# A new order of the slots in the cross-attention pipeline: scores, maxima, values and key preparation, with a ring of four probability buffers

## The chip, the cores and the metric

The kernel runs on one core of a Trainium2 chip. The metric is the time of one execution in microseconds of device time; the kernel before was run three times on the chip, and the median is what counts.

## The reference

The reference runs four layers in a row on `x` (16 batches, 56 rows, 128 features), with a context `ctx` of 16 x 1500 x 128 and a condition vector per batch. Layer 0 is a single-head attention over the context followed by a gated mixture of three experts. Layers 1 to 3 each contain a **cross-attention over the 1500 context rows with 16 heads of 8 features**; layers 2 and 3 also have a self-attention over the 56 rows and a feed-forward block. Cut to what matters, a cross-attention is:

```
kv     = norm_or_not(ctx) @ Wkv + bkv          # 1500 keys and values per batch
scores = q @ k^T / sqrt(8)                     # per batch and head: 56 x 1500
out    = softmax(scores) @ v                   # 56 x 8 per head
x      = x + out @ Wp + bp
```

The three cross-attentions take most of the time, and the change touches them alone (all of `cross(layer)` on each engine, and SP's part for layers 1 to 3).

## The kernel before

All engines run their own hand-written instruction stream and meet through semaphores; nothing is reordered by a scheduler. In a cross-attention a batch is worked on in **12 slots** `c = 0..11`, one for each chunk of 125 context rows. Three batches are in work at once: the `batch` itself, whose scores, exponentials and values are computed; the `following` batch, whose row maxima are computed; and the batch `behind` that, whose context is transposed and turned into keys and values. `pipeline` runs `attend` once per batch: two batches written out, a loop of six passes with two batches each, and four batches written out.

The pieces of a slot, and their short names in this text:

- **S(c)**, `scores` on TensorE (L1142): eight matmuls into a ring of three half banks (`SC_RING = 3`). Before it writes a half that is still in use it waits for ScalarE's exponential of the chunk before (`exp_done`). S(0) also waits until both parts of the shift row of this batch have been copied (`shift_done` from VectorE, `shift_done1` from ScalarE).
- **exp(c)**, ScalarE (L795): two activations, one per half, into `probs[c % RING]`.
- **V(c)**, `values` on TensorE (L1114): 16 matmul records of one chunk's probabilities with the values, accumulated in bank 6. It waits for both halves of exp(c). They are issued two chunks at a time.
- **U(u)**, `unit` on TensorE (L1087), 24 per batch: one matmul of 500 columns into a ring of three banks (`MX_RING = 3`), and VectorE's maximum over it (L1552). U(u) waits for VectorE's maximum of u - 3. `MAXES[c]` says how many are issued in slot c.
- **shift** (L1103): eight small matmuls that turn the negated maxima of the following batch into rows. They write bank 3, which U(0) of the next batch writes too, so U(0) waits for both copies of the shift rows.
- **misc**, nine steps per batch for the batch behind: T0 to T2 (transpose a third of the context), K0 to K2 (keys), Vm0 to Vm2 (values; written V in `MISC`). All nine write **one bank, bank 7**: each waits until the one before has been copied out. A T or a Vm is copied by ScalarE (L720, L729). A K is first read by ScalarE (`k_hi`, L725), and then by VectorE (`k_lo`, L1460), which needs `k_hi`. `SLOT_MISC` gives the slot of each: `(False, k)` is step k of `behind`, `(True, 8)` is Vm2 of `following`.
- **join_pair** (L1130), once for two batches, in the even batch (p = 0) at `PAIR_SLOT`: it writes bank 7 too, waits for K1's copies, and VectorE's `divide` (L1586) reads it; K2 waits for that (`attn_out`).
- **finish** (L1574): VectorE reads bank 6 after V(11); V(0) of the next batch waits for it.
- **SP** issues the DMAs of a batch in one queue: `load` (context of batch b + 4, waits for T2), `k_out` t (k_hi and k_lo of a third to DRAM), `k_in` t (six DMAs that bring it back stacked as `k_st`; waits for `k_out` t to land), `q_scores` and `q_max` (the stacked queries for S and for U).

In the kernel before, a slot of TensorE is S(c), then `MAXES[c]` units, then in odd slots from 3 on V(c - 3) and V(c - 2), then the join, then the misc step. At the batch's end stand shift, V(10) and V(11).

## Time and profile before

| | |
|---|---|
| median of three runs | 2058.93 us (2052.45 to 2065.33) |
| the profiled execution: its own time | 2058.93 us |
| its span, first to last instruction | 2057.1 us |
| mean granted TensorE clock | 0.872 of full speed |
| TensorE matmul busy | 1695.6 us (82%) |
| VectorE busy | 1235.9 us (60%) |
| ScalarE busy | 1009.7 us (49%) |

How to read it: the busy shares are means over stages that differ. From their first batch to the start of their last, the three cross-attentions run from 407 to 811 us, 1008 to 1389 us and 1604 to 1989 us. There TensorE's matmuls are busy for some nine tenths of the time, and what counts is each stretch in which it waits, and who ended that wait. Of the 48 batches of the three layers, 45 have a following batch, and in these the slots are full. In the steady stretch a pair of batches repeats within some tenths of a microsecond: an odd one of 23.6 us and an even one of about 27.3 us that holds the join.

### The profile page before, as it was taken

To read this page: it belongs to the slowest core of one execution; us is meant where nothing else is said; L and a number is where in the kernel's file an instruction comes from. 1 tells how busy PE (TensorE), PEld (TensorE's weight loads), DVE (VectorE), ACT (ScalarE), POOL (GpSimd) and SP (SyncE) were. 2 spreads that over 40 slices of the span, in tenths; PEclk is the share of its full clock that TensorE was granted. 3 is DMA by queue.
4 is the path that set the end of the run, shared out by engine and by line. 5 is a ranking of instruction groups with operands and counts; after the bars stand their busy time and mean duration, and the time that the engine had idled before them with its cause. 6 is when DMAs were issued, how large, how long until landed. Compare 5 with 4: busy or idle time off the path is not lost.

```text
span 2057.1 us, 53938 instructions
## 1 busy us (share of the span) xinstructions
PE 1695.6 (82%) x20495; PEld 1053.3 (51%) x20495; DVE 1235.9 (60%) x2433; ACT 1009.7 (49%) x1911; POOL 424.9 (21%) x611
## 2 busy tenths in 40 slices
PE   4788777698888998786698999987785988999986
PEld 3455543365555655443355555665342555555554
DVE  5455443576675776265677777761454776777752
ACT  1243322175665666242366666663231565666652
POOL 7000124033232313135033444200230000000000
PEclk9799988599898998697699999986886899999986
DMA  5011122233343332040334444420041334343310
GB/s 174 31 69 67 45 50 56 55 100 108 105 116 88 112 99 71 1 94 12 79 112 114 118 120 114 109 83 1 5 101 33 91 102 114 113 113 114 97 42 9
DMA packets 178547, 166.47 MB, mean 81 GB/s; under 512 B 67551, under 2 KB 168099, under 8 KB 178403
## 3 DMA queue, kind: packets, MB, share of 16 engines
q1 hardware_dynamic: 176818, 163.35, 28.7%
q8 instruction: 106, 1.74, 0.4%
q10 hardware_dynamic: 1008, 1.05, 0.2%
q14 instruction: 39, 0.31, 0.0%
q0 software_dynamic: 576, 0.02, 0.0%
HBM read 114.46 MB, written 40.08 MB: 75 GB/s over the span
## 4 chain that ended last, share of the span: by engine, by line
PE 60%; DVE 15%; ACT 10%; issue 9%; DMA 3%; SPq 2%; POOL 1%; DVEq 0%; ACTq 0%; POOLq 0%
PE PS L1125 8%; PE PS L1022 8%; PE PS L1152 7%; PE PS L1016 7%; PE PS L862 6%; PE PS L1099 5%; DVE mx L1552 5%; PE PS L1011 3%; PE PS L941 3%; DVE k_lo L1460 2%; PE PS L1227 2%; ACT q_parts L795 2%; PE PS L959 2%; DMA k_dram<-k_lo 2%; ACT cxT L720 1%
## 5 line engine op out<-in xcount | busy, mean ns | idle before, releaser
L1552 DVE TENSOR_REDUCE mx<-PS 112x1 f32<-112x500 f32 x1152 | 722.7, 673 | 252.5 <-PE PS L1099 246.3
L795 ACT ACTIVATE q_parts<-PS 125x448 f32<-125x448 f32 x1152 | 563.0, 544 | 197.9 <-PE PS L1152 195.3
L585 POOL TENSOR_SCALAR cx<-cx,norm_b 125x128 f32<-125x128 f32 x384 | 304.3, 807 | 458.2 <-DMA cx<-in_ctx 351.1
L1099 PE MATMUL PS<-k_st,q_mx 50*112 50x500 f16 x1152 | 297.3, 418 | 58.4 <-issue 24.1
L1152 PE MATMUL PS<-q_st,k_st 50*125 50x112 f16 x4608 | 269.5, 240 | 54.5 <-ACT q_parts L795 20.8
L1152 PEld LDWEIGHTS PS<-q_st,k_st 50*125 50x125 f16 x4608 | 191.5, 144 | 238.1 <-ACT q_parts L795 135.3
L1125 PE MATMUL PS<-q_parts,v_sb 125*18 125x112 f32 x9216 | 311.6, 280 | 0.0
L1125 PEld LDWEIGHTS PS<-q_parts,v_sb 125*18 125x18 f32 x9216 | 230.8, 105 | 57.4 <-issue 41.2
L1099 PEld LDWEIGHTS PS<-k_st,q_mx 50*112 50x112 f16 x1152 | 101.7, 137 | 121.9 <-DVE mx L1552 64.9
L725 ACT ACTIVATE k_hi<-PS,vec 128x500 f16<-128x500 f32 x144 | 97.6, 678 | 116.9 <-PE PS L1016 116.9
L729 ACT ACTIVATE v_sb<-PS 125x512 f32<-125x512 f32 x144 | 87.3, 606 | 128.2 <-PE PS L1022 128.1
L1460 DVE SCALAR_TENSOR_TENSOR k_lo<-PS,vec,k_hi 128x500 f16<-128x500 f32 x144 | 105.1, 730 | 19.9 <-ACT k_hi L725 19.9
L1011 PE MATMUL PS<-ident,cx 125*128 125x125 f32 x576 | 98.1, 296 | 21.9 <-ACT cxT L717 11.4
L1011 PEld LDWEIGHTS PS<-ident,cx 125*128 125x128 f32 x576 | 63.2, 147 | 63.0 <-issue 26.1
L1571 DVE CAST q_st<-PS 2x448 f16<-2x448 f32 x48 | 29.4, 612 | 88.3 <-PE PS L1110 88.3
L1016 PE MATMUL PS<-cxT,L_xcond_Wkv 128*128 128x500 f32 x96 | 57.8, 686 | 22.3 <-DVE OALL L1592 11.7
L813 ACT ACTIVATE A<-A 56x896 f32<-56x896 f32 x32 | 30.4, 951 | 92.4 <-DVE A L1655 92.4
L1392 DVE TENSOR_REDUCE neg<-PS 56x1 f32<-56x1500 f32 x16 | 27.4, 1712 | 77.0 <-PE PS L941 77.0
L1227 PE MATMUL PS<-q_parts,A_first 128*56 128x448 f32 x128 | 69.7, 633 | 0.0
L720 ACT ACTIVATE cxT<-PS 128x500 f32<-128x500 f32 x96 | 57.1, 595 | 24.9 <-PE PS L1011 24.9
L1016 PE MATMUL PS<-cxT,L_xcond_W_kvc 128*128 128x500 f32 x96 | 54.8, 654 | 16.2 <-DVE OALL L1592 11.7
L544 POOL COPY A_first<-A 128x56 f32 (+1 forms) x32 | 7.4, 231 | 293.4 <-DVE A L1640 198.1
(266 smaller groups left out, 2028.6 us busy)
## 6 DMA issues: line engine op xcount, KB each, us to landing
k_st<-k_dram SPq DMA_DIRECT2D x864, 62.5 KB, 2.2
cx<-in_ctx SPq DMA_DIRECT2D x56, 750.0 KB
k_dram<-k_hi SPq DMA_DIRECT2D x144, 125.0 KB, 1.8
k_dram<-k_lo SPq DMA_DIRECT2D x144, 125.0 KB, 2.0
v_sb<-in_ctx SPq DMA_DIRECT2D x8, 750.0 KB
q_mx<-q_all SPq DMA_DIRECT2D x48, 99.8 KB
q_st<-q_all SPq DMA_DIRECT2D x48, 99.8 KB
q_all<-q_dram SPq DMA_DIRECT2D x18, 196.0 KB, 6.9
```

What stands on the lines that cost most here:

```text
L585: last = pool.tensor_scalar(cx[:, p, c, :], cx[:, p, c, :], norm_b[:, p, 0, c:c + 1], norm_b[:, p, 1, c:c + 1], ALU.subtract, ALU.mult)
L795: act.activation(probs[:, c % RING, u * HR:(u + 1) * HR], PS[0:KC, (2 * c + u) % SC_RING, 0:HR], ACT.Exp).then_inc(sem("exp_done"), 1)
L862: last = mm(dst[:, u, :], wt, r(u), start=(k == 0), stop=(k == len(rows) - 1))
L1011: last = pe.transpose(PS[:, bank, c * KC:(c + 1) * KC], cx[:, p, TC * t + c, :], ident[0:KC, 0:KC])
L1016: mm(PS[:, bank, 0:TK], cr["kw"], cxT[:, TK * t:TK * t + TK], start=True, stop=True)\
L1022: last = mm(PS[0:KC, bank, c * D:(c + 1) * D], cxT[:, k0:k0 + KC], cr["vw"], start=True, stop=True)
L1099: mm(PS[0:PW, MX_BANK + u % MX_RING, 0:TK], q_mx[64 * a:64 * a + ROWS, p, k, :], k_st[64 * a:64 * a + ROWS, p, k, TK * t:TK * t + TK], sta ...
L1125: last = mm(PS[32 * j:32 * j + VW, PV_BANK, k * PW:k * PW + PW], v_sb[:, p, c, r, :], probs[:, c % RING, r * PW:r * PW + PW], start=(c == ...
L1152: last = mm(PS[0:KC, (2 * c + a) % SC_RING, k * PW:k * PW + PW], k_st[64 * a:64 * a + ROWS, p, k, c * KC:(c + 1) * KC], q_st[64 * a:64 * a ...
L1227: last = mm(PS[0:T, 2 * p + u, 0:HR], q_b[:, p, :], km_b[:, p, NP * u:NP * u + NP, :].rearrange("p h t -> p (h t)"), start=True, stop=True)
L1460: dve.scalar_tensor_tensor(out=k_lo[:, cols], in0=PS[:, bank, 0:TK], scalar=cr["kb"], in1=k_hi[:, cols], op0=ALU.add, op1=ALU.subtract)\
L1552: dve.tensor_reduce(mx[:, r, t:t + 1], PS[0:PW, MX_BANK + u % MX_RING, 0:TK], AX.X, ALU.max)\
```

## The change

It rewrites the order of the slots on all four engines and of the DMAs on SP; what is computed stays the same.

- `RING` goes from 6 to 4 probability buffers; the tile's size stays within 4 * R.
- `SLOT_MISC`: K1, K2, Vm0, Vm1 move from slots 6, 8, 10, 11 to 5, 7, 8, 10. `MAXES` ends two slots earlier, `PAIR_SLOT` is 6 instead of 7, and `shift` is issued in slot 11 behind S(11).
- TensorE: V(c - 2), V(c - 1) stand in even slots from 2 on, behind the misc step; a third unit of a slot stands behind them. V(10) and V(11) move into slot 0 of the next batch. In slot 0, S(0) comes last, behind the units and Vm2.
- ScalarE: a slot's misc copy comes after the slot's exponentials instead of before those of the next slot, except Vm2's, which comes ahead of exp(0).
- VectorE: `finish` comes first in slot 0, and `k_low` and `divide` one slot earlier in its own count.
- SP: `k_out` 1 before `k_in` 0, `k_out` 2 before `k_in` 1, and `q_max` last instead of first.

```diff
-RING = 6
+RING = 4
-SLOT_MISC = {0: (True, 8), 1: (False, 0), 2: (False, 1), 3: (False, 2), 4: (False, 3), 6: (False, 4),
-             8: (False, 5), 10: (False, 6), 11: (False, 7)}
-MAXES = [2, 2, 2, 2, 2, 2, 2, 3, 2, 3, 2, 0]
-PAIR_SLOT = 7
+SLOT_MISC = {0: (True, 8), 1: (False, 0), 2: (False, 1), 3: (False, 2), 4: (False, 3), 5: (False, 4),
+             7: (False, 5), 8: (False, 6), 10: (False, 7)}
+MAXES = [2, 3, 2, 3, 2, 2, 3, 2, 3, 2, 0, 0]
+SHIFT_SLOT = 11
+PAIR_SLOT = 6
...
(SP, attend)
                     if behind:
-                        q_max(behind)
                         if not (isinstance(b, int) and b + 4 >= B):
                             load((b + 4, i + 2, p))
                         k_out(behind, 0)
+                        k_out(behind, 1)
                         k_in(behind, 0)
-                        k_out(behind, 1)
+                        k_out(behind, 2)
                         k_in(behind, 1)
-                        k_out(behind, 2)
+                        q_max(behind)
...
(ScalarE, attend)
-                        of_next, k = SLOT_MISC.get(c - 1, (False, None))
-                        if k is not None and (following if of_next else behind):
-                            misc(following if of_next else behind, k)
+                        if c == 0 and following:
+                            misc(following, SLOT_MISC[0][1])
                         ge(act, "pv_done", n - (RING - 1))
...
-                    if behind:
-                        misc(behind, SLOT_MISC[C - 1][1])
-                    if following:
-                        shift_rows(following)
+                        if c and c in SLOT_MISC and behind:
+                            misc(behind, SLOT_MISC[c][1])
+                        if following and c == SHIFT_SLOT:
+                            shift_rows(following)
...
(TensorE, attend)
                     for c in range(C):
-                        scores(batch, c)
-                        for t in range(u, u + MAXES[c]) if following else ():
+                        if c:
+                            scores(batch, c)
+                        elif before:
+                            values(before, C - 2)
+                            values(before, C - 1)
+                        tiles = list(range(u, u + MAXES[c])) if following else []
+                        u += MAXES[c]
+                        for t in tiles[:2]:
                             unit(following, t)
-                        u += MAXES[c]
-                        if c % 2 and c > 1:
-                            values(batch, c - 3)
-                            values(batch, c - 2)
                         if joins and c == PAIR_SLOT:
                             join_pair(i - 1, behind)
...
+                        if c and c % 2 == 0:
+                            values(batch, c - 2)
+                            values(batch, c - 1)
+                        for t in tiles[2:]:
+                            unit(following, t)
+                        if c == 0:
+                            scores(batch, c)
+                        if following and c == SHIFT_SLOT:
+                            shift(following)
...
(VectorE, attend)
                     for c in range(C):
+                        if c == 0 and not start:
+                            finish((b - 1, None, 1 - p))
                         tiles = list(range(u, u + MAXES[c])) if following else []
                         u += MAXES[c]
                         if tiles:
                             unit(following, tiles.pop(0))
...
-                        if p == 0 and not start and c == PAIR_SLOT + 1:
+                        if p == 0 and not start and c == PAIR_SLOT:
                             divide(i - 1)
-                        of_next, k = SLOT_MISC.get(c - 1, (True, None))
-                        if behind and not of_next:
-                            k_low(behind, k)
+                        if c in SLOT_MISC and not SLOT_MISC[c][0] and behind:
+                            k_low(behind, SLOT_MISC[c][1])
```

**Order, first place: TensorE at the seam of two batches** (an odd batch to the even one behind it, in the loop of layer 1). L1152 is S, L1125 V, L1099 U, L1022 Vm2, L1011 T0, L1110 shift. Before, the last values stand ahead of the loop's branch, and two units and Vm2 stand between S(0) and S(1):

```order
L1152 MATMUL PS<-q_st,k_st 125x112 [waits shift_done1,exp_done,shift_done,q_loaded0]
L1152 MATMUL PS<-q_st,k_st 125x112 x7
L1099 MATMUL PS<-k_st,q_mx 112x500 [waits k_stacked0,shift_done1,max_done,shift_done,q_mx_loaded1]
L1099 MATMUL PS<-k_st,q_mx 112x500 [waits max_done]
L1022 MATMUL PS<-L1_xcond_Wkv,cxT 125x128 [waits cxT_done,v_done]
L1022 MATMUL PS<-L1_xcond_Wkv,cxT 125x128 x3
L1152 MATMUL PS<-q_st,k_st 125x112 [waits exp_done]
L1152 MATMUL PS<-q_st,k_st 125x112 x7
```

After the change, from V(11) of the batch before on:

```order
L1125 MATMUL PS<-q_parts,v_sb 18x112 [waits exp_done]
L1125 MATMUL PS<-q_parts,v_sb 18x112 x7
L1099 MATMUL PS<-k_st,q_mx 112x500 [waits k_stacked0,shift_done1,max_done,shift_done,q_mx_loaded1]
L1099 MATMUL PS<-k_st,q_mx 112x500 [waits max_done]
L1022 MATMUL PS<-L1_xcond_Wkv,cxT 125x128 [waits cxT_done,v_done]
L1022 MATMUL PS<-L1_xcond_Wkv,cxT 125x128 x3
L1152 MATMUL PS<-q_st,k_st 125x112 [waits shift_done1,exp_done,shift_done,q_loaded0]
L1152 MATMUL PS<-q_st,k_st 125x112 x7
L1152 MATMUL PS<-q_st,k_st 125x112 [waits exp_done]
L1152 MATMUL PS<-q_st,k_st 125x112 x7
L1099 MATMUL PS<-k_st,q_mx 112x500 [waits max_done] x2
```

S(0) has moved behind Vm2, and S(1) now stands right behind S(0).

**Second place: TensorE between K2 and Vm0** in the even batch (L1016 is a K, L1022 a Vm). Before, two slots lie between them:

```order
L1016 MATMUL PS<-cxT,L1_xcond_Wkv 128x500 [waits k_lo_done,cxT_done,k_hi_done,attn_out]
L1152 MATMUL PS<-q_st,k_st 125x112 [waits exp_done]
L1152 MATMUL PS<-q_st,k_st 125x112 x7
L1099 MATMUL PS<-k_st,q_mx 112x500 [waits max_done] x3
L1125 MATMUL PS<-q_parts,v_sb 18x112 [waits exp_done]
L1125 MATMUL PS<-q_parts,v_sb 18x112 x7
L1125 MATMUL PS<-q_parts,v_sb 18x112 [waits exp_done]
L1125 MATMUL PS<-q_parts,v_sb 18x112 x7
L1152 MATMUL PS<-q_st,k_st 125x112 [waits exp_done]
L1152 MATMUL PS<-q_st,k_st 125x112 x7
L1099 MATMUL PS<-k_st,q_mx 112x500 [waits max_done] x2
L1022 MATMUL PS<-L1_xcond_Wkv,cxT 125x128 [waits cxT_done,k_lo_done,k_hi_done]
```

After the change, one S and two units:

```order
L1016 MATMUL PS<-cxT,L1_xcond_Wkv 128x500 [waits k_lo_done,cxT_done,k_hi_done,attn_out]
L1152 MATMUL PS<-q_st,k_st 125x112 [waits exp_done]
L1152 MATMUL PS<-q_st,k_st 125x112 x7
L1099 MATMUL PS<-k_st,q_mx 112x500 [waits max_done] x2
L1022 MATMUL PS<-L1_xcond_Wkv,cxT 125x128 [waits cxT_done,k_lo_done,k_hi_done]
L1022 MATMUL PS<-L1_xcond_Wkv,cxT 125x128 x3
L1125 MATMUL PS<-q_parts,v_sb 18x112 [waits exp_done]
```

The values and the third unit now stand behind Vm0 or in other slots.

**Third place: SP's queue**, one batch of the loop after the change, from the context load on (the line numbers are those of the changed kernel, one higher):

```order
L374 DMA cx<-in_ctx 125x1536
L408 DMA k_dram<-k_hi 128x500 [waits k_lo_done,k_stacked0,ident_done]
L408 DMA k_dram<-k_lo 128x500
L408 DMA k_dram<-k_hi 128x500 [waits k_lo_done,k_stacked1,ident_done]
L408 DMA k_dram<-k_lo 128x500
L420 DMA k_st<-k_dram 16x4x500 [waits k_out0,scores_ready,ident_done]
L420 DMA k_st<-k_dram 16x4x500 x5
L408 DMA k_dram<-k_hi 128x500 [waits k_lo_done,k_stacked2,ident_done]
L408 DMA k_dram<-k_lo 128x500
L420 DMA k_st<-k_dram 16x4x500 [waits k_out1,scores_ready,ident_done]
L420 DMA k_st<-k_dram 16x4x500 x5
L455 DMA q_mx<-q_all 114x4x112
```

The load of `q_mx`, which stood ahead of the context load, is now the last of the batch's DMAs.

## Rows read from the trace of the kernel before

**Rows 1.** Table by windows: an even batch, an odd batch, a disturbed even batch.

```profile
core 0: us, PE busy (x) PEld busy (x) DVE busy (x) ACT busy (x) POOL busy (x), PEclk, DMA share, GB/s
1210.93:1238.19 27.26, 24.31 (x371) 15.74 (x371) 19.60 (x35) 16.90 (x34) 12.02 (x19) 0.94 0.43 120
1238.19:1261.81 23.62, 22.41 (x362) 14.33 (x363) 18.44 (x33) 16.86 (x34) 8.23 (x11) 1.00 0.40 112
1707.47:1740.90 33.43, 26.88 (x371) 17.66 (x371) 19.58 (x35) 17.35 (x34) 0.00 (x0) 0.85 0.42 118
```

**Rows 2.** Who PE waited for, whole span: total us, times, longest us.

```profile
PE PS L1016 <- DVE OALL L1592: 35.2, 18, 2.0
...
PE PS L1152 <- ACT q_st L782: 15.7, 40, 0.4
PE PS L1099 <- DVE mx L1552: 11.9, 36, 0.7
...
PE PS L1099 <- DMA k_st<-k_dram: 6.2, 4, 3.6
...
PE PS L1152 <- DVE OALL L1592: 5.5, 3, 1.8
```

**Rows 3.** PE's timeline in the even batch: start us, us, instruction, [idle before <-releaser].

```profile
1224.62 0.67 PE L1138 MATMUL PS<-acc,to_dims 128*128 128x112 f32 x4
...
1225.66 0.44 PE L1152 MATMUL PS<-q_st,k_st 50*125 50x112 f16 x8
...
1228.29 1.61 PE L1016 MATMUL PS<-cxT,L_xcond_W_kvc 128*128 128x500 f32 x2 [1.98 <-DVE OALL L1592]
```

**Rows 4.** PE's timeline in the odd batch: S(0), slot 4 on, slot 7, slot 8, slot 9.

```profile
1238.19 0.44 PE L1152 MATMUL PS<-q_st,k_st 50*125 50x112 f16 x8 [0.39 <-ACT q_st L782]
...
1245.70 1.10 PE L1016 MATMUL PS<-cxT,L_xcond_W_kvc 128*128 128x500 f32 x2
1246.74 0.44 PE L1152 MATMUL PS<-q_st,k_st 50*125 50x112 f16 x8
1247.01 0.38 PE L1099 MATMUL PS<-k_st,q_mx 50*112 50x500 f16 x2
1247.32 0.96 PE L1125 MATMUL PS<-q_parts,v_sb 125*18 125x112 f32 x32
1248.21 0.44 PE L1152 MATMUL PS<-q_st,k_st 50*125 50x112 f16 x8
...
1250.13 0.85 PE L1099 MATMUL PS<-k_st,q_mx 50*112 50x500 f16 x3
...
1252.08 0.84 PE L1099 MATMUL PS<-k_st,q_mx 50*112 50x500 f16 x2
...
1254.16 0.59 PE L1099 MATMUL PS<-k_st,q_mx 50*112 50x500 f16 x3
```

**Rows 5.** ACT's timeline around the same odd batch: copy of the shift row, k_hi of K0.

```profile
1237.40 0.54 ACT L782 ACTIVATE q_st<-PS 2x448 f16<-2x448 f32 x1
...
1246.93 0.68 ACT L725 ACTIVATE k_hi<-PS,vec 128x500 f16<-128x500 f32 x1 [0.41 <-PE PS L1016]
```

**Rows 6.** DVE's timeline in the same odd batch: k_lo of K0, four maxima.

```profile
1248.02 0.73 DVE L1460 SCALAR_TENSOR_TENSOR k_lo<-PS,vec,k_hi 128x500 f16<-128x500 f32 x1
...
1251.78 2.42 DVE L1552 TENSOR_REDUCE mx<-PS 112x1 f32<-112x500 f32 x4
```

**Rows 7.** PE's timeline in the last batch of layer 3: S(0), S(1).

```profile
1990.07 0.44 PE L1152 MATMUL PS<-q_st,k_st 50*125 50x112 f16 x8
1991.20 0.44 PE L1152 MATMUL PS<-q_st,k_st 50*125 50x112 f16 x8 [0.69 <-ACT q_parts L795]
```

**Rows 8.** SP's queue in the even batch: context load, k_in 0.

```profile
1219.90 0.50 SPq L373 DMA_DIRECT2D cx<-in_ctx  x1
...
1229.10 2.67 SPq L419 DMA_DIRECT2D k_st<-k_dram  x6
```

**Rows 9.** The page's DMA issues: size each, us from issue to landing.

```profile
k_st<-k_dram SPq DMA_DIRECT2D x864, 62.5 KB, 2.2
```

More of the change, by code:

```diff
@@ L195, in build @@
         orec = sb("orec", [128, 2 * T])
-        q_parts = sb("q_parts", [128, RING * R])
+        q_parts = sb("q_parts", [128, 4 * R])
         probs = q_parts[0:KC, 0:RING * R].rearrange("p (n r) -> p n r", n=RING)
@@ L1166, in attend @@
                     start = isinstance(b, int) and b == 0
+                    before = None if start else (b - 1, None, 1 - p)
                     joins = p == 0 and not start
                     for c in range(C):
[L1169 to L1170 removed]
+                        if c:
[6 more added lines that the diff above has]
+                        for t in tiles[:2]:
                             unit(following, t)
[L1172 to L1175 removed]
                         if joins and c == PAIR_SLOT:
@@ L1608, in attend @@
                             unit(following, tiles.pop(0))
-                        if c == 0 and not start:
-                            finish((b - 1, None, 1 - p))
-                        if p == 0 and not start and c == PAIR_SLOT + 1:
+                        if p == 0 and not start and c == PAIR_SLOT:
                             divide(i - 1)
-                        of_next, k = SLOT_MISC.get(c - 1, (True, None))
-                        if behind and not of_next:
-                            k_low(behind, k)
+                        if c in SLOT_MISC and not SLOT_MISC[c][0] and behind:
+                            k_low(behind, SLOT_MISC[c][1])
                         for t in tiles:
                             unit(following, t)
-                    if following:
-                        shift(following)
+                        if following and c == SHIFT_SLOT:
+                            shift(following)
                     if isinstance(b, int) and b == B - 1:
```

6 lines of the change are left out of this document (2 added, 4 removed).

## Prediction

> **What bounds the kernel now.** I read the waits of TensorE first (who ended them), then the table by windows with one window per batch, then the timelines of PE, ACT, DVE and SP beside each other. In the steady stretch an odd batch takes 23.62 us and an even one 27.26 us, a pair 50.9 us, with PE busy for 22.41 and 24.31 of them [rows 1]. So PE paces the cross-attentions, and a new order of the same matmuls can only change how long PE waits.
>
> It waits at five places now [rows 2, 3, 4]. In even batches K2 waits for the divided pair: 1.98 us [rows 3], 35.2 us in 18 such waits. S(0) waits 0.39 us for ACT's shift row, 15.7 us in all. One unit waits for a maximum at the longest stretch of units, 0.32 us each as a rule, 11.9 us in all. Units also run stretched: three take 0.85 us in slot 7 and 0.59 us in slot 9, two take 0.84 in slot 8 and 0.38 in slot 5, which is 0.26 + 0.46 = 0.72 us of hidden waiting for VectorE [rows 4]. T0 waits some 0.2 us for a copy (my estimate, from the pieces of slot 1; it is the smallest term). An odd batch then has 0.39 + 0.32 + 0.72 + 0.2 = 1.6 us of waits and 22.0 us of work; the even one has the join besides, 1.04 us from its first record to the next S [rows 3].
>
> **Pieces.** From PE's start of a K to the start of k_hi 1.23 us (1245.70 to 1246.93) [rows 4, 5]; k_hi 0.68; k_lo 0.73 [rows 6]; each hand-over about 0.06, the gap between an exponential's end and S(1) [rows 7]: there S to S is 1.13 us where ACT has nothing else, 0.53 to the first exponential, 0.54 for its first half. A K step therefore holds bank 7 for about **2.75 us** (1.23 + 0.68 + 0.73 + 2 x 0.06). PE's own pieces are K 1.04, S 0.27, two units 0.31 to 0.42, two V 0.89 [rows 4]. A maximum costs 2.42 / 4 = 0.61 us on DVE [rows 6].
>
> **What the change removes.** The waits above (1.6 us in the odd batch). Of K2's wait for the join little is left: V(4), V(5), a unit and S(7) now cover `divide`. On SP, `k_out` 1 is issued while the context load still fills the queue: `k_in` 0 starts 9.2 us after that load [rows 8]. Two round trips to DRAM go out of the chain, so the stack waits go: 6.2 us in four waits [rows 2], and the slow clock behind the longest of them (that batch takes 33.43 us against 27.26, of which 3.6 are the wait [rows 1, 2], so 2.5 more): together I credit 9 us.
>
> **What it adds, per full batch.**
>
> (a) Seam, V(11). Behind S(11) stand only shift and V(10) (S some 0.35, shift 0.1, V 0.89 / 2 = 0.45: 0.9 us), then V(11), which needs both halves of exp(11): 0.53 + 2 x 0.54 = 1.5 to 1.6. Wait **0.55** (0.3 to 0.6).
>
> (b) Seam, U(0). It writes bank 3 and needs ACT's shift row, whose copy (0.54) stands behind exp(11). Today S(0) starts 0.25 us after that copy's end (1237.94 to 1238.19) [rows 4, 5]. Copy end 1.45 + 0.54, plus 0.25 is 2.25, and PE is there at 1.95. Wait **0.3** (0 to 0.4). `q_mx` could be later: see below.
>
> (c) S(1) right behind S(0). Two units and Vm2 lay between them. Now S(1) follows after 0.3 and needs the first half of exp(0), and ACT copies Vm2 just ahead of it: 1.13 to 1.2 us [rows 7]. Wait **0.85** (0.75 to 0.95).
>
> (d) Behind K1, now one slot after K0. On DVE `k_lo` K1 stands ahead of U(13)'s maximum. In the odd batch PE reaches U(16) 2.5 us after K1's start (1.04 + 0.27 + 0.31 + 0.89) and U(13)'s maximum ends at 2.7 + 0.6 = 3.35: wait 0.85. U(18) needs U(15)'s, two maxima later at 4.55, and PE is there at 4.1: 0.45 more. Sum **1.3** (0.8 to 1.9). In the even batch the join is there at 1.8 and bank 7 is free at 2.75: wait 0.95. Then join and `divide` go through (1.04, and some 1.3 on DVE), and U(18) waits for maxima queued behind `divide`, 0.5 or more; I take **1.7** (1.0 to 2.2).
>
> (e) Vm0, one slot behind K2 with nothing but S(8) and two units between: 1.04 + 0.27 + 0.45 = 1.75 against 2.75. Wait **1.0** (0.8 to 1.1). Queued behind it are V(6), V(7) and all of S(9); ACT and DVE wait for those.
>
> (f) S(10). Slot 9 is S(9) and two units, 0.7 us, against 1.13. Wait **0.45** (0.3 to 0.5).
>
> The trace of before shows (c) and (f) directly in the last batches, where S follows S [rows 7]; (a), (b), (d) and (e) are sums of rows. For (d), (e) and the join the lower ends are what is left if DVE has no backlog.
>
> All nine misc steps write bank 7, and rows 4 to 6 give 2.75 us for a K's stay in it. The Trainium skill (Perfetto Trace Analysis, Optimizing Tensor Performance, on matmuls) says that independent groups should rotate through PSUM banks so that one's evacuation overlaps the next one's matmuls. By that rule K2 and Vm0, drawn closer with the same single bank, lose their overlap: the wait (e) above, and no gain; the rows of before, where two slots lie between them and no wait shows, agree.
>
> **Edits at nothing.** RING = 4: exp(c) needs V(c - 4), which is issued in slot c - 2 or earlier, over a slot ahead. If that cover went, exp and then S would wait; I see no slot where it does. The earlier end of the units: shift is never late. `finish` first on DVE: it holds U(0)'s maximum some 0.6 us, and V(0) comes two slots later.
>
> **q_mx.** In SP's queue it now comes behind `k_in` 0, `k_out` 2 and `k_in` 1: load + 9.2 + 2.7 + 0.8 + 2.7 = 15.4 us, its own issue 0.8 and a landing that no row shows; the nearest, that of a `k_in` DMA, is 2.2 us [rows 9], and I allow 2 to 3: 18.2 to 19.2 after the load. PE needs it for U(0), in my layout 18.7 us after T2 in an odd batch and over a microsecond later in an even one. That is a bound of 0 to 0.5 us in odd batches, and I take 0.2.
>
> **Sum.** Odd: 22.0 + 0.55 + 0.3 + 0.85 + 1.3 + 1.0 + 0.45 = 26.45. Even: 22.0 + 1.04 + 0.55 + 0.3 + 0.85 + 1.7 + 1.0 + 0.45 = 27.9. A pair is 54.35 against 50.9, so +3.45. The 45 full batches are 22.5 pairs: +78; minus 9 for the stack waits, plus 22.5 x 0.2 = 4.5: **+73 us**. The profiled execution took 2058.93 us (span 2057.1), which is also the median of the three runs, so I forecast 2132. With all waits at their low ends a pair grows by 1.0 us (2 x 2.15 + 0.8 + 1.0 = 6.1 of waits against 5.9 now, and 0.8 of slow clock and small pieces that I do not expect to vanish), which gives 2059 + 22 - 9 = 2072; with all at the high ends (10.9 of waits) by 5, 2059 + 113 - 9 = 2163.
>
> **Rivals.**
> 1. *Faster.* The DMA chain through SP is the true pacer: from one context load to the next SP runs through 9.2 us of waiting, three `k_in` of 2.7 and three round trips, close to a batch. Freed of it, PE would take its waits in the slack. All of today's waits go and none of mine matters: 35.2 + 15.7 + 11.9 + 9, and the three joins that show at S instead, 5.5 [rows 2]: -77, **1982**. For it: layer 1 and the 33.43 us batch. Against it: PE waited for `k_st` four times in the whole program [rows 2]. It decides once my waits fall under 60% of what I forecast (5.9 us of a pair's 9.5).
> 2. *Even.* (d) is small because DVE catches up in the slots before, and the rest pays just for the join: within 1%, about **2062**.
> 3. *Slow clock.* Today the even batches run at a granted clock of 0.94 and the odd ones at 1.00 [rows 1]; the granted clock falls to its lower level, 1.2 GHz, behind some long waits, and K2 behind the join's wait takes 1.61 us where a K takes 1.10 [rows 3, 4]. After the change PE stands still for 1.7 of the 5 us around every seam. If that drops the clock for two slots each time, half as much again on two slots of some 1.4 us each is 1.4 us, and 45 x 1.4 = 63 more: **2195**. Against it: a join's 2 us did not always do it. The Trainium skill (TensorE: Matmul & The Clock Gate, on a second failure mode from PSUM queue cycling) describes an engine that idles briefly and often between groups and so oscillates between its two clocks; by it this case would be the likelier one, and the odd batch at 1.00 with four short waits speaks against.
> 4. *q_mx late* by a full microsecond in every batch: +40, **2170**. Against it: the slack of even batches.
>
> **How the numbers follow.** Forecast (2072 to 2163) 0.58; slow clock 0.09 and q_mx late 0.06, both slower; even 0.13; faster 0.14. A measurement here tells about 1% from no change. Slower by over 1%: 0.58 + 0.09 + 0.06 = 0.73; within 1%: 0.13; faster: 0.14. The range of 8 in 10 takes in half of the even case and most of the slow ones: 2045 to 2190.
>
> **What would show it.** In the new profile PE should wait: S(1) for `q_parts` of ACT about 0.85 us in every full batch; Vm0 for `k_lo` of DVE about 1 us in every full batch; V(11) for `q_parts`, 0.5; the join for `k_lo`, 0.9; units for `mx` far over 11.9 us in total. The waits for OALL and `k_st` should be gone or near zero. Odd batches should take about 26.5 us and even ones 27.9. The forecast is wrong if odd batches stay under 24.5 us, if Vm0 doesn't wait, or if even batches fall by more than odd ones rise.

## The result, and the profile after

The changed kernel takes 2191.51 us (median of 4 runs, 2187.17 to 2195.18), the kernel before 2055.69 us (2047.41 to 2065.33) on the same chip: a ratio of **1.0651, 95% interval 1.0604 to 1.0697**. It is slower by some 136 us where 73 us was forecast. The profiled execution after has a span of 2195.3 us.

The waits of TensorE in the changed kernel, against [rows 2]:

```profile
PE PS L1152 <- ACT q_parts L795: 68.1, 116, 2.0
PE PS L1022 <- ACT k_hi L726: 39.3, 39, 1.0
PE PS L1099 <- DVE mx L1562: 36.6, 113, 0.7
PE PS L1099 <- DMA q_mx<-q_all: 33.2, 19, 11.8
...
PE PS L1138 <- DVE k_lo L1470: 18.9, 18, 1.1
PE PS L1125 <- ACT q_parts L795: 18.3, 48, 0.4
```

Three waits of before (K2 for OALL, S(0) for the shift row, units for k_st) are gone from the list; six kinds have come or grown in their place. (S for `q_parts` stood at 20.8 us before, units for `mx` at 11.9.) One of the q_mx waits, 11.8 us, is the start of a layer and was there before; the 18 others, 21.4 us, are new. L1022 is Vm0: the wait is put down to k_hi, but the order shows that it needs k_lo too, which ends last.

The same as a timeline, an undisturbed even batch in the loop of layer 2, from the join on, and the seam behind it:

```profile
1290.50 0.67 PE L1138 MATMUL PS<-acc,to_dims 128*128 128x112 f32 x4 [1.05 <-DVE k_lo L1470]
...
1293.58 0.41 PE L1099 MATMUL PS<-k_st,q_mx 50*112 50x500 f16 x1 [0.42 <-DVE mx L1562]
...
1296.62 1.11 PE L1022 MATMUL PS<-L_xcond_W_kvc,cxT 128*125 128x128 f32 x8 [1.01 <-ACT k_hi L726]
...
1299.77 0.44 PE L1152 MATMUL PS<-q_st,k_st 50*125 50x112 f16 x8 [0.37 <-ACT q_parts L795]
...
1303.60 0.58 PE L1125 MATMUL PS<-q_parts,v_sb 125*18 125x112 f32 x16 [0.38 <-ACT q_parts L795]
```

In the order of time: the join waits for K1, a unit for a maximum, Vm0 for K2, S(10) for exp(9), V(11) for exp(11). After each seam U(0) waits 0.26 or 0.27 us, for which the profile names no releaser, and S(1) 0.75 us for exp(0). K1 waits 0.29 us besides, ahead of the join. Batch by batch, from one copy of the shift row to the next, the undisturbed batches take 27.0 us (odd) and 28.4 us (even) where they took 23.6 and 27.3 [rows 1].

Many batches are longer than that. The table by windows, for 28.0 us of an undisturbed even batch, an undisturbed odd one, and a disturbed even one (us, PE busy, PEld, DVE, ACT, POOL, then the granted clock):

```profile
1276.00:1304.00 28.00, 23.41 (x370) 15.69 (x370) 19.35 (x35) 17.02 (x34) 9.58 (x14) 1.00 0.37 102
1850.90:1877.90 27.00, 22.81 (x363) 14.85 (x363) 18.39 (x33) 17.13 (x35) 0.00 (x0) 1.00 0.37 106
1817.10:1850.90 33.80, 27.80 (x370) 18.80 (x370) 19.67 (x35) 17.35 (x35) 0.00 (x0) 0.85 0.32 89
```

The third one begins with this seam on PE:

```profile
1817.13 0.58 PE L1125 MATMUL PS<-q_parts,v_sb 125*18 125x112 f32 x16 [0.36 <-ACT q_parts L795]
1819.25 0.57 PE L1099 MATMUL PS<-k_st,q_mx 50*112 50x500 f16 x2 [1.54 <-DMA q_mx<-q_all]
1819.75 1.14 PE L1022 MATMUL PS<-L_xcond_ca_vw,cxT 128*125 128x128 f32 x8
1820.82 0.44 PE L1152 MATMUL PS<-q_st,k_st 50*125 50x112 f16 x8
1822.01 0.68 PE L1152 MATMUL PS<-q_st,k_st 50*125 50x112 f16 x8 [0.75 <-ACT q_parts L795]
1822.48 0.62 PE L1099 MATMUL PS<-k_st,q_mx 50*112 50x500 f16 x2
```

V(11), U(0), S(1): three waits within 5 us, one of them for q_mx, and from S(1) on the same S takes 0.68 instead of 0.44 us. The granted clock has fallen to half of full speed, 1.2 GHz, as the window of the next four microseconds shows (0.50):

```profile
1823.00:1827.00 4.00, 4.00 (x33) 2.81 (x35) 3.11 (x5) 2.65 (x6) 0.00 (x0) 0.50 0.00 0
```

A late q_mx is not behind every long batch: the odd one of 32.0 us from 1303.6 on starts with the usual waits of a seam (0.38, 0.26 and 0.76 us), and its mean clock is 0.79 all the same.

SP's queue ahead of the seam at 1817 shows why q_mx is late there:

```profile
1798.94 0.30 SPq L374 DMA_DIRECT2D cx<-in_ctx  x1
...
1807.99 3.77 SPq L420 DMA_DIRECT2D k_st<-k_dram  x6
1811.94 0.34 SPq L408 DMA_DIRECT2D k_dram<-k_hi  x1
1812.32 0.43 SPq L408 DMA_DIRECT2D k_dram<-k_lo  x1
1812.93 2.69 SPq L420 DMA_DIRECT2D k_st<-k_dram  x6
1815.85 0.83 SPq L455 DMA_DIRECT2D q_mx<-q_all  x1
```

`q_mx` is issued 16.9 us after the context load and U(0) starts 3.4 us after that issue. The six DMAs of `k_in` 0 took 3.77 us to issue here, where the usual is 2.67; `k_out` 2 goes out right behind them and hardly waits.

On VectorE one group of the page has changed most: k_lo's own work is the same as before, but the idle time in front of it is 149.4 us where it was 19.9 (the kernel before first):

```profile
L1460 DVE SCALAR_TENSOR_TENSOR k_lo<-PS,vec,k_hi 128x500 f16<-128x500 f32 x144 | 105.1, 730 | 19.9 <-ACT k_hi L725 19.9
L1470 DVE SCALAR_TENSOR_TENSOR k_lo<-PS,vec,k_hi 128x500 f16<-128x500 f32 x144 | 106.2, 738 | 149.4 <-ACT k_hi L726 149.4
```

### The profile page after: what moved, and what is told of

Read it like the earlier page. It is cut to its first block, busy times and chain, and to the rows that moved or that the text cites. A ratio compares the mean times of both kernels' runs of the same rounds, so it can differ in the third digit from the quotient of the medians.

```text
span 2195.3 us, 53895 instructions
## 1 busy us (share of the span) xinstructions
PE 1746.8 (80%) x20495; PEld 1095.3 (50%) x20495; DVE 1236.7 (56%) x2433; ACT 1023.1 (47%) x1911; POOL 421.2 (19%) x611
## 3 DMA queue, kind: packets, MB, share of 16 engines
q10 hardware_dynamic: 1008, 1.05, 0.1%
## 4 chain that ended last, share of the span: by engine, by line
PE 53%; DVE 14%; issue 10%; ACT 9%; DMA 6%; SPq 5%; POOL 1%; DVEq 0%; ACTq 0%; POOLq 0%
PE PS L1125 8%; DVE mx L1562 6%; PE PS L1022 6%; PE PS L1016 6%; PE PS L862 6%; PE PS L1099 6%; PE PS L1152 5%; SPq L420 4%; ACT q_parts L795 3%; DMA q_mx<-q_all 3%; DMA k_dram<-k_lo 3%; PE PS L941 3%; ACT k_hi L726 2%; PE PS L1011 2%; PE PS L1237 2%
## 5 line engine op out<-in xcount | busy, mean ns | idle before, releaser
L1562 DVE TENSOR_REDUCE mx<-PS 112x1 f32<-112x500 f32 x1152 | 705.3, 671 | 243.4 <-PE PS L1099 243.2
L1099 PE MATMUL PS<-k_st,q_mx 50*112 50x500 f16 x1152 | 354.2, 431 | 106.8 <-DVE mx L1562 36.6
L1152 PE MATMUL PS<-q_st,k_st 50*125 50x112 f16 x4608 | 305.8, 240 | 68.8 <-ACT q_parts L795 68.1
L1125 PE MATMUL PS<-q_parts,v_sb 125*18 125x112 f32 x9216 | 318.7, 279 | 18.3 <-ACT q_parts L795 18.3
L1152 PEld LDWEIGHTS PS<-q_st,k_st 50*125 50x125 f16 x4608 | 226.1, 144 | 199.3 <-ACT q_parts L795 135.0
L1125 PEld LDWEIGHTS PS<-q_parts,v_sb 125*18 125x18 f32 x9216 | 223.9, 104 | 97.2 <-ACT q_parts L795 66.7
L1099 PEld LDWEIGHTS PS<-k_st,q_mx 50*112 50x112 f16 x1152 | 122.9, 136 | 214.2 <-issue 105.1
L1470 DVE SCALAR_TENSOR_TENSOR k_lo<-PS,vec,k_hi 128x500 f16<-128x500 f32 x144 | 106.2, 738 | 149.4 <-ACT k_hi L726 149.4
L1011 PE MATMUL PS<-ident,cx 125*128 125x125 f32 x576 | 107.9, 317 | 9.2 <-ACT cxT L718 7.4
L1011 PEld LDWEIGHTS PS<-ident,cx 125*128 125x128 f32 x576 | 69.6, 158 | 51.7 <-issue 38.2
L1022 PE MATMUL PS<-L_xcond_Wkv,cxT 128*125 128x128 f32 x384 | 59.4, 302 | 17.6 <-ACT k_hi L726 14.1
L1022 PE MATMUL PS<-L_xcond_ca_vw,cxT 128*125 128x128 f32 x384 | 59.8, 303 | 16.0 <-ACT k_hi L726 13.1
L1022 PE MATMUL PS<-L_xcond_W_kvc,cxT 128*125 128x128 f32 x384 | 58.9, 300 | 15.6 <-ACT k_hi L726 12.1
L1402 DVE TENSOR_REDUCE neg<-PS 56x1 f32<-56x1500 f32 x16 | 27.4, 1712 | 77.8 <-PE PS L941 77.8
L1590 DVE TENSOR_SCALAR acc<-PS,head_mask 128x112 f32<-128x112 f32 x48 | 16.0, 334 | 92.4 <-PE PS L1125 92.4
```

The lines of the kernel that those rows point to most:

```text
L1011: last = pe.transpose(PS[:, bank, c * KC:(c + 1) * KC], cx[:, p, TC * t + c, :], ident[0:KC, 0:KC])
L1022: last = mm(PS[0:KC, bank, c * D:(c + 1) * D], cxT[:, k0:k0 + KC], cr["vw"], start=True, stop=True)
L1099: mm(PS[0:PW, MX_BANK + u % MX_RING, 0:TK], q_mx[64 * a:64 * a + ROWS, p, k, :], k_st[64 * a:64 * a + ROWS, p, k, TK * t:TK * t + TK], sta ...
L1125: last = mm(PS[32 * j:32 * j + VW, PV_BANK, k * PW:k * PW + PW], v_sb[:, p, c, r, :], probs[:, c % RING, r * PW:r * PW + PW], start=(c == ...
L1152: last = mm(PS[0:KC, (2 * c + a) % SC_RING, k * PW:k * PW + PW], k_st[64 * a:64 * a + ROWS, p, k, c * KC:(c + 1) * KC], q_st[64 * a:64 * a ...
L1562: dve.tensor_reduce(mx[:, r, t:t + 1], PS[0:PW, MX_BANK + u % MX_RING, 0:TK], AX.X, ALU.max)\
```

## The experiments

All ratios are to the kernel before on the same chip, with their 95% intervals.

**e1: the changed kernel, with q_max first again.**

```diff
                     if behind:
+                        q_max(behind)
                         if not (isinstance(b, int) and b + 4 >= B):
...
                         k_in(behind, 1)
-                        q_max(behind)
```

> The changed kernel (2191.5 us) with one line moved back: SP issues q_max first again, the rest of SP's new order and all other engines stay. Theory A (q_mx comes last in SP's queue, lands late, and TensorE's longer stand at the seam also drops its clock there): the waits for q_mx in the layers (21 us) go, and with them most of the some 77 us by which batches exceed their steady 27.0 and 28.4 us; the time falls by 45 to 75 us, to 2116 to 2146. Theory B (the new small waits drop the clock by themselves, q_mx or not): it falls by no more than 25 us, to 2166 or above, and batches of 30 us and more stay.

Measured: 1.0506 (1.0452 to 1.0560), against 1.0651 for the whole change: 0.0145, some 30 us, came from that one line (the two ratios were measured on different chips, and each interval is half a per cent to either side, so some 10 us of that are open). This is between the two theories, and nearer to B's bound of 25 us than to A's of 45. The waits for q_mx in the layers are gone, and most batches take 27.0 and 28.4 us, but some of 29 to 32 us remain, as B said:

```profile
PE PS L1152 <- ACT q_parts L795: 69.0, 116, 2.0
...
PE PS L1099 <- DMA q_mx<-q_all: 11.8, 1, 11.8
```

**e2: the kernel before, with SP's new order alone.**

```diff
-                        q_max(behind)
...
                         k_out(behind, 0)
-                        k_in(behind, 0)
                         k_out(behind, 1)
-                        k_in(behind, 1)
+                        k_in(behind, 0)
                         k_out(behind, 2)
+                        k_in(behind, 1)
+                        q_max(behind)
```

> The kernel before (2055.7 us) with SP's new order alone (k_out 1 before k_in 0, k_out 2 before k_in 1, q_max last). Theory A: in the old slots U(0) stands behind S(0), about 27.2 or 23.6 us after the last one; q_mx lands some 18 to 19.5 us after the context load and would be late in odd batches by about 0.5 us: 2060 to 2085 us. Rival: the interleaved k_out and k_in free the DMA chain, the four waits for k_st go and nothing else is late: 2035 to 2050.

Measured: 2198.33 us, **1.0760** (1.0690 to 1.0829): as slow as the whole change or slower, far outside what I expected. The rival is out too. The waits for q_mx sum to 77.6 us, 65.8 without the layer's start, and the mean clock falls to 0.845. PE and SP in layer 2:

```profile
1163.91 0.78 PE L1099 MATMUL PS<-k_st,q_mx 50*112 50x500 f16 x2 [3.96 <-DMA q_mx<-q_all]
```

```profile
1183.44 2.67 SPq L419 DMA_DIRECT2D k_st<-k_dram  x6
1189.43 0.34 SPq L407 DMA_DIRECT2D k_dram<-k_hi  x1
...
1190.42 2.70 SPq L419 DMA_DIRECT2D k_st<-k_dram  x6
1193.37 0.84 SPq L454 DMA_DIRECT2D q_mx<-q_all  x1
```

`k_in` 0 is through at 1186.1, and then SP stands until 1189.4 for `k_out` 2, that is for K2's k_lo. With K2 in slot 8, and behind the join, that is late in the batch, and `k_in` 1 and `q_mx` queue behind it. The change has K2 in slot 7: there the gap between `k_in` 0 and `k_out` 2 was 0.8 us in the undisturbed even batch shown above, and 0.2 us ahead of the seam at 1817.

**e3: e1, with Vm0 in slot 9.**

```diff
-             7: (False, 5), 8: (False, 6), 10: (False, 7)}
+             7: (False, 5), 9: (False, 6), 10: (False, 7)}
```

> e1 with Vm0 moved from slot 8 to slot 9, so that V(6), V(7) and a unit lie between K2 and Vm0. Theory: Vm0's wait for K2's copies (1.01 us a batch) and S(10)'s wait for exp(9) (0.37) go, Vm1 now waits some 0.45 us for Vm0's copy; 0.9 us a full batch, 35 to 45 us less than e1. Rival (the time is set by VectorE's queue, the wait only shows elsewhere, at units for mx): less than 15 us under e1.

Measured: 1.0511 (1.0440 to 1.0581), the same as e1; the rival holds. Vm0's wait for K2 is gone from the list, but units now wait 66.8 us for maxima where they waited 35.2 in e1, and batches take 27.4 and 28.8 us. So the 1 us at Vm0 is not saved by giving Vm0 a later slot: it shows again at the units.

**e4: e1, with S(0) first in slot 0, and exp(0) ahead of Vm2's copy.**

```diff
                             values(before, C - 1)
+                        if c == 0:
+                            scores(batch, c)
                         tiles = list(range(u, u + MAXES[c])) if following else []
...
-                        if c == 0:
-                            scores(batch, c)
...
(ScalarE)
-                        if c == 0 and following:
-                            misc(following, SLOT_MISC[0][1])
                         ge(act, "pv_done", n - (RING - 1))
...
+                        if c == 0 and following:
+                            misc(following, SLOT_MISC[0][1])
                         if c and c in SLOT_MISC and behind:
```

> e1 with S(0) put back ahead of the units and Vm2 in slot 0 on TensorE (V(10) and V(11) of the batch before stay ahead of it), and on ScalarE exp(0) ahead of the copy of Vm2. Theory: S(1)'s wait for exp(0), 0.75 us, goes, and U(0)'s wait for the shift row is taken over by S(0): 0.8 to 0.95 us a full batch, 34 to 43 us less than e1. Rival (the wait only moves to T0 or V(0)): less than 15 us under e1.

Measured: 1.0193 (1.0128 to 1.0259), 0.031 under e1, some 64 us, more than expected. S(1)'s wait is gone, V(11)'s stays. Batches take 26.1 to 26.2 and 27.5 us, 1.75 us less a pair, which over 22.5 pairs is 39 us. The rest are longer batches that are no longer there, and the shorter last batch of each layer: the mean clock is 0.897 against 0.883.

**e5 and e6: e1 and e4, each with the old slots of the misc steps and of the join.**

```diff
-SLOT_MISC = {0: (True, 8), 1: (False, 0), 2: (False, 1), 3: (False, 2), 4: (False, 3), 5: (False, 4),
-             7: (False, 5), 8: (False, 6), 10: (False, 7)}
+SLOT_MISC = {0: (True, 8), 1: (False, 0), 2: (False, 1), 3: (False, 2), 4: (False, 3), 6: (False, 4),
+             8: (False, 5), 10: (False, 6), 11: (False, 7)}
-PAIR_SLOT = 6
+PAIR_SLOT = 7
```

> e1 (1.0506 of the kernel before) with the old slots of the misc steps (K1 in 6, K2 in 8, Vm0 in 10, Vm1 in 11) and of the join (7); the rest of the new order, the seam with S(0) last among it, stays. Theory (a K step holds bank 7 for 2.75 us, and K1, the join, K2 and Vm0 stand too close): the waits for K copies go (0.3 + 1.0 us a batch, 1.05 at the join), the units' waits for mx behind K1 (0.8 to 1.0), and V(11)'s 0.38; the join's division costs K2 some 0.6. A pair falls from 55.4 to about 50 us: 110 to 130 us less than e1, 0.985 to 1.0 of the kernel before. Rival (the units' packing, three in slots 1, 3, 6 and 8, makes the waits, whatever slot the K steps have): less than 60 us under e1.

> e4 (1.0193 of the kernel before: S(0) ahead of units and Vm2) with the old slots of the misc steps and of the join too. Theory: the two parts add up; e4 lay 60 us under e1, so this lies some 40 to 60 us under e5: a pair of 47.5 to 48.5 us, 0.96 to 0.975 of the kernel before, faster than both kernels. Rival (the waits cover each other): no more than 20 us under e5.

Measured: e5 1.0431 (1.0367 to 1.0495), e6 1.0139 (1.0076 to 1.0202). That is 0.0075 and 0.0054 under e1 and e4, some 15 and 11 us with overlapping intervals, where I had expected 110 to 130 us for the slots; both of the times that I expected failed, and e5's rival (less than 60 us) held in its number. The seam's part does add up: e6 lies 0.029 under e5, as e4 lay 0.031 under e1. In e5 no wait for K copies is in the list any more, but units wait 65.4 us for maxima, U(0) some 0.47 us for the shift row, and K2 0.8 us for the join. Its VectorE in one odd batch shows where the units' waits come from:

```profile
1301.90 0.74 DVE L1470 SCALAR_TENSOR_TENSOR k_lo<-PS,vec,k_hi 128x500 f16<-128x500 f32 x1 [1.08 <-ACT k_hi L726]
1302.56 3.01 DVE L1562 TENSOR_REDUCE mx<-PS 112x1 f32<-112x500 f32 x5
1306.65 0.74 DVE L1470 SCALAR_TENSOR_TENSOR k_lo<-PS,vec,k_hi 128x500 f16<-128x500 f32 x1 [1.08 <-ACT k_hi L726]
1307.31 2.42 DVE L1562 TENSOR_REDUCE mx<-PS 112x1 f32<-112x500 f32 x4
```

VectorE stands still 1.08 us in front of each k_lo, and then has four or five maxima in a row, all of them late. The change had moved `k_low` one slot forward in VectorE's queue, ahead of the second unit of the K step's own slot, and k_hi is not there yet. I had read this edit, and priced only the maximum that ends behind K1's k_lo, not the standstill. This is theory C, tested by e9 to e11.

**e7: the kernel before, with k_out and k_in interleaved, q_max first.**

```diff
                         k_out(behind, 0)
-                        k_in(behind, 0)
                         k_out(behind, 1)
-                        k_in(behind, 1)
+                        k_in(behind, 0)
                         k_out(behind, 2)
+                        k_in(behind, 1)
```

> The kernel before with SP's k_out 1 ahead of k_in 0 and k_out 2 ahead of k_in 1, q_max first as before. Theory: what made e2 slow was q_max in the last place, behind K2's k_out, and not the interleaving; the interleaving by itself takes away the waits for k_st: 0.985 to 1.0 of the kernel before. Rival (k_in 0 now stands behind K1's k_out, k_in 1 behind K2's, and is late itself): 1.01 or more.

Measured: 0.9931 (0.9893 to 0.9969), so the interleaving alone gains some 14 us, and the four waits for k_st are gone. e2 differs from it in q_max's place alone, so that place costs 0.083 there. No run had q_max last with the old order of `k_out` and `k_in`.

**e8: the kernel before, with RING = 4.**

> The kernel before with a ring of four probability buffers instead of six, all else as before. Theory (exp(c) needs V(c - 4), issued at least a slot earlier): no change, 0.995 to 1.005. Rival (the smaller ring holds up the exponentials and is part of the loss): 1.01 or more.

Measured: 1.0011 (0.9969 to 1.0053): in the old order the smaller ring costs nothing that shows.

**e9 and e10: e6 and e1, each with k_low back in its old place on VectorE; e11: the kernel before, with k_low in its new place.**

```diff
(e9, e10)
-                        if p == 0 and not start and c == PAIR_SLOT:
-                            divide(i - 1)
-                        if c in SLOT_MISC and not SLOT_MISC[c][0] and behind:
-                            k_low(behind, SLOT_MISC[c][1])
+                        of_next, k = SLOT_MISC.get(c - 1, (True, None))
+                        if behind and not of_next:
+                            k_low(behind, k)
+                        if p == 0 and not start and c == PAIR_SLOT:
+                            divide(i - 1)
...
(e11)
-                        of_next, k = SLOT_MISC.get(c - 1, (True, None))
-                        if behind and not of_next:
-                            k_low(behind, k)
+                        if c in SLOT_MISC and not SLOT_MISC[c][0] and behind:
+                            k_low(behind, SLOT_MISC[c][1])
```

> e6 (1.0139 of the kernel before: q_max first, S(0) first, old misc slots) with one thing more: VectorE's k_low goes back one slot in its queue, behind the first unit of the next slot, and still ahead of divide. Theory C (new: k_low now stands ahead of its own slot's second unit, while k_hi is not yet there, so VectorE stands idle in front of it, 150 us in all instead of 20, and the maxima queued behind it hold up TensorE's units): the waits of units for mx fall from 54 us to under 20, a pair from 53 to 54 us to 48 to 50, 0.955 to 0.985 of the kernel before. Rival (the third unit behind the values is what makes the units late): at least 1.00.

> e1 (1.0506 of the kernel before: the changed kernel with q_max first) with k_low one slot later in VectorE's queue and ahead of divide. Theory C together with the one bank: the units' waits for mx fall from 35 us to under 15, but K1's and K2's copies then end up to 0.3 us later and the join and Vm0 wait longer: in all 10 to 35 us less than e1. Rival (slots of the K steps alone count, as in my prediction): within 8 us of e1 or slower.

> The kernel before with k_low one slot earlier in VectorE's queue, as in the change, and nothing else. Theory C: VectorE idles about 1 us in front of each k_low, its idle time there rises from 20 us to about 150, and units wait for mx far over 12 us; 1.5 to 2.2 us a full batch, 1.03 to 1.05 of the kernel before. Rival (VectorE has 5 us of slack a batch, so its order is free): 0.995 to 1.01.

Measured: e9 **1.0347** (1.0281 to 1.0414), e10 **1.0951** (1.0879 to 1.1024), e11 **1.1288** (1.1202 to 1.1374). In all three VectorE did what theory C says: the idle time in front of k_lo is 19.9 us in e9 and e10, and 212.7 us in e11, where units wait for maxima. The time rose by some 262 us there, against 1.03 to 1.05 expected:

```profile
L1460 DVE SCALAR_TENSOR_TENSOR k_lo<-PS,vec,k_hi 128x500 f16<-128x500 f32 x144 | 106.2, 737 | 212.7 <-ACT k_hi L725 212.7
PE PS L1099 <- DVE mx L1552: 142.4, 174, 1.6
```

But e9 and e10 got slower, not faster, by some 0.021 against e6 and 0.045 against e1. Of the time, theory C foretold neither, and both rivals' numbers held (at least 1.00; slower than e1). The reason that e9's rival gave did not: with its third units where they were, the units' waits for maxima fell from 54.4 us in e6 to 8.3 in e9, so it was k_low's place that made them, not the third unit and not the packing of the units. e10's PE in an even batch, from K1 on, shows the other side of the same trade:

```profile
1384.00 1.08 PE L1016 MATMUL PS<-cxT,L_xcond_W_kvc 128*128 128x500 f32 x2 [1.46 <-issue]
...
1387.16 0.67 PE L1138 MATMUL PS<-acc,to_dims 128*128 128x112 f32 x4 [1.51 <-DVE k_lo L1470]
...
1395.62 2.04 PE L1022 MATMUL PS<-L_xcond_W_kvc,cxT 128*125 128x128 f32 x8 [1.46 <-issue]
```

With k_low one slot later, bank 7 is held longer: K1, the join and Vm0 now wait 1.5 us each, and at Vm0 the clock has fallen (2.04 us against 1.11). VectorE's timeline shows the holder ahead of that K1:

```profile
1382.58 0.68 DVE L1562 TENSOR_REDUCE mx<-PS 112x1 f32<-112x500 f32 x1 [1.26 <-PE PS L1099]
1383.17 0.73 DVE L1470 SCALAR_TENSOR_TENSOR k_lo<-PS,vec,k_hi 128x500 f16<-128x500 f32 x1
```

K0's k_lo now stands behind the maximum of slot 5's first unit. VectorE waits 1.26 us until TensorE has issued that unit, k_lo ends at 1383.9, and K1 starts at 1384.0. In the kernel before, k_low has the same later place and no such wait shows; there K1 and K2 have two slots. e9 has the old spacing, yet its join still waits 1.66 us, K2 0.80 for the join's division, Vm0 0.80 and S(6) 0.42: the values now stand in the even slots, in which the K steps are too, so slots 5, 7 and 9 hold only an S and some units. That this is the reason is read from the order and was not tested by a run (PE's timeline of e9):

```profile
1256.10 0.44 PE L1152 MATMUL PS<-q_st,k_st 50*125 50x112 f16 x8 [0.42 <-ACT q_parts L793]
...
1261.55 0.67 PE L1138 MATMUL PS<-acc,to_dims 128*128 128x112 f32 x4 [1.66 <-DVE k_lo L1470]
```

**e12: a version meant to beat both.** e7, with shift and its copy on ScalarE ahead of Vm1 in slot 11, and in even batches the third unit of slot 7 behind the join, and `divide` ahead of that unit's maximum.

```diff
(TensorE)
...
+                        held = tiles[2:] if joins and c == PAIR_SLOT else []
+                        for t in tiles[:len(tiles) - len(held)]:
                             unit(following, t)
...
                             join_pair(i - 1, behind)
+                        for t in held:
+                            unit(following, t)
+                        if following and c == C - 1:
+                            shift(following)
                         if c in SLOT_MISC:
...
-                    if following:
-                        shift(following)
                     values(batch, C - 2)
...
(ScalarE)
+                    if following:
+                        shift_rows(following)
                     if behind:
                         misc(behind, SLOT_MISC[C - 1][1])
-                    if following:
-                        shift_rows(following)
...
(VectorE)
-                        if p == 0 and not start and c == PAIR_SLOT + 1:
-                            divide(i - 1)
...
+                        joins = p == 0 and not start and c == PAIR_SLOT
+                        if joins:
+                            if tiles:
+                                unit(following, tiles.pop(0))
+                            divide(i - 1)
```

> A version meant to beat both: e7 (the kernel before with k_out and k_in interleaved) with shift issued in slot 11 ahead of Vm1 and its copy on ScalarE ahead of Vm1's, and in even batches slot 7's third unit behind the join and divide ahead of that unit's maximum on VectorE. Theory: S(0)'s wait for the shift row (16 us) goes, K2's wait for the join falls from 1.98 to about 0.5 us (30 us over 21 joins), and even batches stay at the full clock: 0.96 to 0.98 of the kernel before. Rival (the waits show again at units for mx or at Vm1): 0.985 or more.

Measured: 1969.34 us, **0.9558** (0.9477 to 0.9639), a little better than expected. PE's waits at the join of an even batch:

```profile
1180.61 0.67 PE L1138 MATMUL PS<-acc,to_dims 128*128 128x112 f32 x4 [0.61 <-DVE k_lo L1464]
...
1183.12 1.10 PE L1016 MATMUL PS<-cxT,L_xcond_W_kvc 128*128 128x500 f32 x2 [0.61 <-DVE OALL L1596]
```

K2's 1.98 us [rows 3] are 0.61, at the price of 0.61 at the join; S(0) no longer waits. In layers 2 and 3 batches take 22.8 and 24.9 us, and the even ones too run at the full clock, where one of before had 0.94 [rows 1]:

```profile
1164.97:1189.85 24.88, 23.09 (x371) 15.32 (x371) 19.50 (x35) 16.83 (x34) 11.21 (x18) 1.00 0.45 122
```

How the gain divides between the shift row and the join was not measured.

## Why the prediction was right or wrong

The sign and the main mechanism were right: PE paces the stage, and the new order replaces five waits with more. The size was not: 73 us forecast, some 136 measured, and 2191.5 lies 1.5 us above the upper end of the range. (The sum with all waits at their high ends, 2163, is a little short: the high ends of (a) to (f) add up to 11.2 us a pair, not 10.9, which gives 2169.)

- **What goes.** As forecast: the waits for OALL and k_st and S(0)'s wait are gone.
- **(a) Seam, V(11)**: forecast 0.55, measured 0.38. **(b) U(0)**: 0.3, measured 0.27 where q_mx is in time; the profile names no releaser there, and in e5 it names the copy of the shift row. **(c) S(1)**: 0.85, measured 0.75. e4 shows its price: with S(0) first again, 0.031 of the time goes.
- **(d) Behind K1.** Join: forecast 0.95, measured 1.05, and 0.42 at the unit after it, 1.47 against 1.7; in odd batches the units wait 0.66 + 0.17 = 0.83 against 1.3. K1's own 0.29 in both I had not forecast. The sizes fit roughly, the reason was incomplete: I took K1's spacing for the cause, and e5 shows that with the old spacing the waits only move to the units. In TensorE's old order the place of k_low on VectorE (theory C) makes units wait by itself, as e11 shows. In the new order that same place is the cheaper of the two: with k_low moved back, e9 and e10 are slower.
- **(e) Vm0**: forecast 1.0, measured 1.01. The same holds: e3 took the wait away and gained nothing. e10 shows the bank's part: where k_low ends later, Vm0 and the join wait 1.5 us.
- **(f) S(10)**: forecast 0.45, measured 0.37.
- **PE's work, 22.0 us.** This term was mis-sized. The undisturbed odd batch has 0.38 + 0.27 + 0.75 + 0.17 + 1.12 + 1.01 + 0.37 = 4.07 us of waits (0.17 at a unit in slot 3, 1.12 for K1 and the units behind it), so 27.0 - 4.07 = 22.9 us are work. I had taken 0.72 us of stretched units out of today's 23.6 us and let none come back; the busy time of an odd batch is 22.81 us now against 22.41 [rows 1]. That this is all of the 0.9 us is not shown. A pair came to 55.4 instead of 54.35, which over 22.5 pairs is 24 us of the miss.
- **q_mx.** This step failed. I put 18.2 to 19.2 us from load to landing against PE's need at 18.7, and took 0.2 us in odd batches. In the seam shown above, U(0) starts 20.3 us after the load: `k_in` 0 took 3.77 us to issue instead of 2.7, `k_out` 2 and its gaps 1.2 instead of 0.8; the 3.4 us from the issue of q_mx to U(0) are as forecast (2.8 to 3.8). A sum with half a microsecond of slack took the usual issue time for a bound, and 18 of the seams were late by 0.2 to 3.0 us. Rival 4 had this mechanism and 0.06 of the chance; e1 gives it some 30 us, and the waits themselves are 21.4. That `k_out` 2 may also stand in this queue for K2 was left out of the sum: in the full batches of the changed kernel it is 0.7 to 1.0 us in even ones and 0.2 in odd ones, and e2 shows it at 3.3 us.
- **Slow clock.** I left it to rival 3. The trace shows it next to my forecast, not instead of it: behind a seam with a late q_mx an even batch takes 33.8 us at 0.85, 5.4 us more than its 28.4, of which the wait for q_mx is 1.54. The mean clock of the whole run is no lower than before (0.87), since the old joins' waits lowered it too [rows 1]. Adding up the batches of the two profiled executions sizes this step. I leave out the last batch of each layer, which makes 21 pairs. Before, they take 30 us more in all than 21 pairs of 50.9; after, 77 us more than 21 pairs of 55.4; in e1, 30 us again. So the longer batches grew by 47 us, where I had them at 9 less and 4.5 more for q_mx, and with q_max first that growth is gone. What part of it is clock alone no run separated. TensorE's busy time rose by 51 us for the same matmuls (1695.6 to 1746.8), and a pair of undisturbed batches has no part in that: 46.4 us busy (22.81, and 23.59 over the 28.4 us from 1275.2 on) against 46.7 before (22.41 + 24.31).
- **At nothing.** RING = 4 costs nothing in the old order (e8). The interleaved DMAs gain 0.7% on the old order (e7), near the 9 us that I credited.
- **Rival 1** (SP's DMA chain paces the program) is out: the chain's gain is e7's 14 us. But the queue of SP is closer to the edge than four waits suggest: one DMA in the wrong place costs 8.3% of the time (e2 against e7).
- **What no step accounts for.** With q_max and S(0) first and the old slots of the misc steps, e6 still takes 1.0139, against 0.9931 for the old order with the same DMAs (e7): some 43 us for what is left: V(10) and V(11) in slot 0, the other values in even slots, the new `MAXES`, the third unit behind them, ScalarE's copies behind the exponentials, shift in slot 11 and the early k_low. Moving k_low back alone makes this worse (e9). These were not taken apart further.

The rule that the Trainium skill gives (Perfetto Trace Analysis, Optimizing Tensor Performance, on matmuls), that independent groups should rotate through PSUM banks, fits e10's 1.5 us waits at bank 7, which is a single bank. Distance alone was not enough: in e3 and e5 the matmuls on that bank were drawn apart and the time hardly changed. On the clock, the Trainium skill (TensorE: Matmul & The Clock Gate, on a second failure mode from PSUM queue cycling) describes an engine that idles briefly between groups often enough to change between its two clocks. e11's trace agrees: an even batch of 33.6 us has waits of 0.17 to 1.98 us and a mean clock of 0.85. The undisturbed batches of the changed kernel do not: nine waits of 0.17 to 1.05 us in 28.4 us, at 1.00.

Still open: what the third unit behind the values, by itself, costs or spares (no run had only that), how e9's slots would do with the values back in odd ones, and why some batches slow down behind a seam with no late q_mx, as the one of 32.0 us does.

## What to carry to other kernels

On an engine that works in order, an instruction that waits is paid for by all that is queued behind it. So price a moved consumer at two places: its own wait where it now stands, and the work behind it. Moving it later frees that work but holds its input buffer longer. Which of the two is dearer depended here on TensorE's order around it: in the old one the early place cost 12.9% (e11), in the new one the late place cost 4.5% (e10 against e1). Before a load goes to the end of a queue, look what every DMA ahead of it waits for, not only how long each takes.

## What the runs showed of the hardware beyond what I had expected

Short waits of TensorE can cost more than their own length. In e11 the units' waits rose from 11.9 to 142.4 us, by 130. Its profiled execution has a span of 2301.5 us against 2057.1, 244 more: 113 of them are idle time of TensorE, and 132 are busy time for the same 20495 matmuls (1827.2 against 1695.6), at a mean granted clock of 0.822 against 0.872. In the other direction, e4's span is 66 us under e1's: 31 us of idle time and 35 of busy time.

It is not so for every wait. The undisturbed batches of the changed kernel have 4.1 to 4.7 us of waits each, none longer than 1.05 us, and run at 1.00; even batches of some 34 us in e11 and e10, with waits of 1.2 to 2.0 and of 1.5 us, run at 0.85. Length alone does not settle it, as the batch of 32.0 us shows, where the clock fell behind the short waits of a usual seam. And a wait that is taken away at one place can come back at another, as in e3, where nothing was gained.
